# Two-layer gated experts with a top network: the last task's step of the second layer also by seven products for eight

## The chip, the cores and the metric

The kernel runs on one core of a Trainium2 chip. The metric is the device time of one execution in microseconds (us). Three runs of the kernel before gave 1971.4, 1971.68 and 1971.82 us. Engines are named as in the profile: PE does the matrix products, PEld is its loading of weights, ACT is ScalarE, DVE is VectorE, POOL is GpSimd (it issues gathers and adding transfers), SP is SyncE (it issues the loads).

## The reference, cut to what matters

For 1024 rows, five table look-ups give five inputs of 1024 numbers. Two layers of ten experts follow (two for each of four tasks, two shared), then a small top network.

```python
def _ple_layer(x, W, b, Gw, Gb, Gsw=None, Gsb=None):
    xe = x[:, EXPERT_IN_IDX, :]
    eo = jax.nn.relu(jnp.einsum('bed,edh->beh', xe, W) + b)
    gates = jax.nn.softmax(jnp.einsum('btd,tdk->btk', x[:, :T, :], Gw) + Gb, axis=-1)
    sel_eo = eo[:, SEL, :]
    task_out = jnp.einsum('btk,btkh->bth', gates, sel_eo)
    ...
h = _ple_layer(inputs, W0, b0, G0w, G0b, Gs0w, Gs0b)
z = _ple_layer(h, W1, b1, G1w, G1b).reshape(B, -1)
h = jnp.maximum(jnp.concatenate([z, dense_ctx], axis=1) @ W_top1 + b_top1, 0.0)
h = jnp.maximum(h @ W_top2 + b_top2, 0.0)
y = h @ W_top3
```

The second layer gives an output for each of the four tasks, and each is a sum of four expert outputs weighted by gates. All is 32-bit floating point.

## The kernel before, in words

The batch is worked in two halves of 512 rows; rows are columns of every matmul. A *unit* is one 128-wide strip of outputs of one expert: the 1024 inputs are eight strips, and for each strip three matmuls of 512 columns are made, weights high x input high, weights low x input high, weights high x input low (L531 to L533). So a unit has 24 matmuls. ACT makes the high parts of weights (`w_hi`, L874) and inputs (`act_hi`, L893), DVE the low parts (`w_lo`, L1313; `act_lo`, L1325), each in a ring of two units. ACT also evacuates each unit's bank with bias and ReLU (L878), and DVE multiplies by gates and adds (L1440 to L1449).

A *step* is 16 units: both experts of a task, or both shared ones. In a half, PE does these steps in order: shared and task 0 to 3 of layer one, shared and task 0 to 3 of layer two. From layer two's second task on, a *tower* of four units follows each step; it multiplies the output of the task before by a part of the top network's weights. The last step, of task 3, is followed by two towers, of task 2 and of task 3.

Two steps of a half are *paired*: layer two's shared step (five pairs) and task 2's (four pairs, `PAIRED_TASK`). There two units, 256 outputs x 1024 inputs x 512 rows, are taken as 2 x 2 blocks and done with seven block products instead of eight (L657). A product is 4 strips x 3 matmuls of 256 columns. For that, four *mixes* of the input's blocks are made once a step: DVE makes the sum in a temporary (L1613 to L1619), ACT its high part (L945), DVE its low part (L1627). And each pair needs four sums of weight blocks. DVE makes three (`w_sum`, L1589, L1594, L1601). The third is made by POOL, with a transfer that adds one block of the loaded weights into another in place (`third_sums`, L502): it is the weight of the fifth product, and ACT waits for it (`sum_q3`) before it takes that block's high part (L935, `quad`). A paired task step begins with four plain units, then come four pairs, then four plain units.

The mixes of task 2 lie in two places that are free by then: the input rows that held the shared output (`x_mix_b`) and those of task 0's output (`x_mix_0`).

POOL runs its own program in order. For the second half it gathers five inputs (L520), 16 gathers each, into the same places of SBUF in which the first half's outputs lie. Each group of four waits until PE has finished a unit whose number stands in a table (`begin`). DVE then *turns* the gathered rows (L1524) at places that a second table sets (`turns`). Before the second half's gathers POOL does the nine adding transfers of the first half's two paired steps.

Nothing is scheduled by a planner: each engine's order is written out by hand, and semaphores join them. Every engine is in order, so that what stands behind a waiting instruction waits too.

Of the kernel before, what the change touches and what calls it, by code (L numbers as in the profile page):

```python
# [66 lines left out]
PAIRED, PLAIN, TPAIRED, PAIRED_TASK = 5, 4, 4, 2  # L67
# [9 lines left out]
def build(nc, ids, dense, tbl_0, tbl_1, tbl_2, tbl_3, tbl_4, w0_first, w0, w1, w_top, w_top2,  # L77
# [6 lines left out]
    with ctx:  # L84
# [11 lines left out]
        def here():  # L96
# [38 lines left out]
        x_mix_b, x_mix_0 = (nc.alloc_sbuf_tensor_at(name, [P, 2, KT // 2, N], f32r, offset=slots_at + t * KT * N * 4)  # L135
                                     for name, t in (("x_mix_b", T), ("x_mix_0", 0)))
# [125 lines left out]
        def pairs_of(h, t=None):  # L262
# [3 lines left out]
            m0 = h * (PAIRED + TPAIRED)  # L266
            tmps = (prod[:, :, :], eo_b[:, 0:2, :])
            if t is None:
                first, second = x_mix_a, x_mix_b
                mixes = (mixed(first, 1), mixed(first, 0), mixed(second, 1), mixed(second, 0))  # L270
                return Pairs(2 * h, h, U0 + U_SH1, e0 + (T + 1) * STEP, PAIRED, m0, True, tuple(top), mixes, tmps,
                             {1: 1, 2: 2, 4: 3, 6: 4})
            first, second = x_mix_b, x_mix_0
            mixes = (mixed(first, 0), mixed(first, 1), mixed(second, 0), mixed(second, 1))
            return Pairs(2 * h + 1, h, U0 + U_T1N + (t - 1) * (STEP + MT1), e0 + (T + 2 + t) * STEP, TPAIRED,
                         m0 + PAIRED, False, (gps[0], gps[1], main[0], main[1]), mixes, tmps,
# [72 lines left out]
        def _(sp):  # L349
# [68 lines left out]
            for h in range(HALVES):  # L418
# [21 lines left out]
                sp.wait_ge(mix_lo, 4 * (2 * h + 1))  # L440
# [25 lines left out]
        def _(pool):  # L466
            pool.wait_ge(idx0_in, 16)
            for bt in range(NBT):
# [11 lines left out]
                      0: [last1 + u for u in (4, 5, 6, 7)],  # L480
                      1: [last1 + u for u in (8, 9, 10, 11)],
# [22 lines left out]
            for h in range(HALVES):  # L504
                if h:
                    third_sums(pairs_of(0))
                    third_sums(pairs_of(0, PAIRED_TASK))
# [15 lines left out]
            for t in (None, PAIRED_TASK):  # L523
# [4 lines left out]
        def _(pe):  # L528
# [306 lines left out]
            for h in range(HALVES):  # L835
# [17 lines left out]
                for t in range(T - 2):  # L853
                    if t + 1 == PAIRED_TASK:
# [6 lines left out]
                plain_step(u, e, s)  # L861
# [8 lines left out]
        def _(act):  # L870
# [314 lines left out]
            def tower_slots(U, V, off, S, chunk, needs=None, last=False, x=False, R=None):  # L1185


                for j in (1, 2):
                    act.wait_ge(unit_done, U + j)
                    split_hi((j + 1) % 2, (off + j + 1) % RAW, V + (off + j + 1) // RAW)  # L1190
                    if R:
# [10 lines left out]
                if R:  # L1202
                    mix_hi_of(R, 4, 3)
                    mix_hi_of(R, 3, 4)
# [13 lines left out]
            for h in range(HALVES):  # L1218
# [34 lines left out]
                for n in range(T - 1):  # L1253
                    t, Sn, Pn, Ut, Vt = n + 1, S + 1 + n * 2, Pb + 8 + n * 8, Un + n * both, Vn + n * (both // RAW)
                    R = pairs_of(h, t) if t == PAIRED_TASK else None
# [3 lines left out]
                    else:  # L1259
# [5 lines left out]
                                R=pairs_of(h, t + 1) if t + 1 == PAIRED_TASK else None)  # L1265
# [27 lines left out]
        def _(dve):  # L1293
# [98 lines left out]
            def tasks_gates(J, Pb):  # L1392
# [7 lines left out]
                dve.wait_ge(mix_lo, 4 * (2 * (Pb // PAIRS) + 1))  # L1400
# [397 lines left out]
            for n in range(KT):  # L1798
# [14 lines left out]
                     {"A": {1: [(1, 1, 0), (1, 1, 1)], 2: [(1, 1, 2), (1, 1, 3)],  # L1813
                            **{j: [(1, 2, j // 2 - 2)] for j in (4, 6, 8, 10)}},
# [3 lines left out]
            for h in range(HALVES):  # L1818
# [46 lines left out]
                for n in range(T - 1):  # L1865
                    t, Sn, Ut, Vt = n + 1, S + 1 + n * 2, Un + n * both, Vn + n * (both // RAW)
                    Pn = Pb + 8 + n * 8
                    R = pairs_of(h, t) if t == PAIRED_TASK else None
# [4 lines left out]
                    else:  # L1873
                        step(Ut, Vt, off, ops, x=turns[h].get("L", {}) if n == T - 2 else {})
                    left = change(Ut + STEP, Vt + STEP // RAW, off, Sn + 1, (t - 1) * KT, ops, more=left)
                    if t + 1 == PAIRED_TASK:
                        coming = pairs_of(h, t + 1)
                        tower_slots(Ut + STEP, Vt + STEP // RAW, off, Sn + 2, (t + 1) * KT,
                                    then=lambda j: mixes_at_tower(coming, t + 1, Pn, j))
                    else:  # L1880
                        parts_of = {1: left[:3], 2: left[3:]}
                        tower_slots(Ut + STEP, Vt + STEP // RAW, off, Sn + 2, (t if n == T - 2 else t + 1) * KT,
                                    then=lambda j: run(parts_of.get(j, ())))
                more = h + 1 < HALVES
                U = Un + (T - 1) * both
                if more:
                    tower_slots(U, U // RAW, off, steps(h + 1)[0], 4 * KT, x=True)
# [79 lines left out]
```

## Time and profile before

| what | value |
|---|---|
| median of three runs | 1971.68 us |
| the profiled execution | 1971.53 us |
| its span, first to last instruction | 1969.7 us |
| granted TensorE clock over the span | 1.000 of full |
| PE busy | 1962.8 us, 100% |
| DVE busy | 1474.3 us, 75% |
| ACT busy | 768.0 us, 39% |
| POOL busy | 196.1 us, 10% |

Some 1.8 us of an execution lie outside the span. Matmuls are pipelined: a row of PE shows a matmul as longer than the distance to the next one, so the pace is read from the distance of two starts.

### The profile page before, as it was taken

The numbers are of one execution on the slowest core, as the hardware profiler recorded it, in microseconds if no ns is written. First come the engines' busy times: TensorE is split into PE (matmuls) and PEld (weight loads), VectorE is DVE, ScalarE is ACT, GpSimd is POOL, SyncE is SP. The second block draws the span as 40 slices with busy tenths as digits, with TensorE's granted clock in tenths as the row PEclk, the third lists the DMA queues.
The fourth block names the chain that finished last, engine by engine and source line by source line (L and its number), as shares of the span: only waits on it lengthen the run. The fifth ranks groups of instructions, "written<-read, shape, count | busy, mean of one in ns | idle before, by whom it ended". The sixth has DMA issues, their size and how long they took to land.

```text
span 1969.7 us, 26535 instructions
## 1 busy us (share of the span) xinstructions
PE 1962.8 (100%) x9560; PEld 1633.8 (83%) x9560; DVE 1474.3 (75%) x1546; ACT 768.0 (39%) x1094; POOL 196.1 (10%) x174
## 2 busy tenths in 40 slices
PE   9999999999999999999999999999999999999999
PEld 8878878888888888888878788788888888898887
DVE  6488988899656668867555888898985666688664
ACT  3333233335533335433434233323354332454333
POOL 5630000000000000057033000000000000000000
PEclk9999999999999999999999999999999999999999
DMA  6543323333432323355244423233243323243321
GB/s 229 171 157 109 128 96 134 123 101 103 132 112 96 117 96 116 124 177 174 96 147 134 131 91 136 92 128 128 96 116 110 123 95 123 92 124 122 117 96 43
DMA packets 71583, 238.25 MB, mean 121 GB/s; under 512 B 9684, under 2 KB 11100, under 8 KB 71496
## 3 DMA queue, kind: packets, MB, share of 16 engines
q1 hardware_dynamic: 60520, 210.16, 32.3%
q0 software_dynamic: 10528, 26.75, 5.0%
q8 instruction: 47, 0.77, 0.2%
q14 instruction: 40, 0.33, 0.0%
q10 hardware_dynamic: 448, 0.24, 0.0%
HBM read 230.27 MB, written 1.08 MB: 117 GB/s over the span
## 4 chain that ended last, share of the span: by engine, by line
PE 98%; DVE 1%; DMA 0%; issue 0%; ACT 0%; POOL 0%
PE main L531 26%; PE main L533 26%; PE main L532 26%; PE top L657 4%; PE top L533 3%; PE top L531 3%; PE top L532 3%; PE gps L657 2%; PE main L657 2%; PE gps L584 1%; PE gps L596 1%; DMA eo_sh<-in_tbl,idx 0%; DVE w_lo L1572 0%; PE gps L571 0%; DVE x_mix_b L1627 0%
## 5 line engine op out<-in xcount | busy, mean ns | idle before, releaser
L531 PE MATMUL main<-act_hi,w_hi 128*128 128x512 f32 (+1 forms) x2280 | 887.8, 389 | 0.6 <-DVE w_lo L1313 0.6
L532 PE MATMUL main<-act_lo,w_hi 128*128 128x512 f32 (+1 forms) x2280 | 886.3, 389 | 0.0
L533 PE MATMUL main<-act_hi,w_lo 128*128 128x512 f32 (+1 forms) x2280 | 886.2, 389 | 0.0
L874 ACT ACTIVATE w_hi<-raw 128x1024 fp32r<-128x1024 f32 (+1 forms) x320 | 337.4, 1055 | 1022.3 <-PE main L533 932.1
L1313 DVE TENSOR_TENSOR w_lo<-raw,w_hi 128x1024 fp32r<-128x1024 f32 (+1 forms) x320 | 389.1, 1216 | 401.9 <-ACT w_hi L874 400.1
L531 PEld LDWEIGHTS main<-act_hi,w_hi 128*128 128x128 f32 x2280 | 427.9, 188 | 97.2 <-issue 7.4
L533 PEld LDWEIGHTS main<-act_hi,w_lo 128*128 128x128 f32 x2280 | 428.0, 188 | 89.0
L532 PEld LDWEIGHTS main<-act_lo,w_hi 128*128 128x128 f32 x2280 | 428.0, 188 | 88.2
L1449 DVE TENSOR_TENSOR slots<-slots,prod 128x1024 f32<-128x1024 f32 (+1 forms) x202 | 245.0, 1213 | 5.6
L520 POOL DMA_INDIRECT slots<-in_tbl,idx x144 | 173.4, 1204 | 247.6 <-PE main L533 127.3
L1325 DVE TENSOR_TENSOR act_lo<-slots,act_hi 128x512 fp32r<-128x512 f32 x216 | 132.8, 683 | 0.5 <-ACT act_hi L1138 0.3
L893 ACT ACTIVATE act_hi<-slots 128x512 fp32r<-128x512 f32 x208 | 119.4, 624 | 6.6 <-DVE slots L1449 4.2
L531 PE MATMUL top<-act_hi,w_hi 128*128 128x512 f32 x264 | 102.7, 389 | 0.0
L532 PE MATMUL top<-act_lo,w_hi 128*128 128x512 f32 x264 | 102.7, 389 | 0.0
L533 PE MATMUL top<-act_hi,w_lo 128*128 128x512 f32 x264 | 102.7, 389 | 0.0
L1442 DVE TENSOR_TENSOR prod<-eo_sh,gate_b 128x1024 f32<-128x1024 f32 x72 | 87.8, 1220 | 1.7
L878 ACT ACTIVATE slots<-main,fixed 128x512 f32<-128x512 f32 x120 | 80.4, 670 | 10.3 <-PE gps L584 10.3
L1449 DVE TENSOR_TENSOR slots<-slots,eo_b 128x1024 f32<-128x1024 f32 x64 | 78.3, 1223 | 5.5 <-DVE eo_b L1442 0.5
L878 ACT ACTIVATE eo_b<-main,fixed 128x512 f32<-128x512 f32 x120 | 80.6, 672 | 3.8 <-DVE slots L1449 2.4
L502 POOL DMA_DIRECT2D raw<-raw x18 | 16.2, 899 | 636.3 <-DVE w_sum L1589 636.3
L1572 DVE TENSOR_TENSOR w_lo<-raw,w_hi 128x512 fp32r<-128x512 f32 x90 | 61.6, 688 | 23.9 <-ACT w_hi L935 23.9
L1440 DVE SCALAR_TENSOR_TENSOR prod<-eo_sh,gate_b 128x1024 f32<-128x1024 f32 x64 | 77.9, 1218 | 0.8 <-DMA gate_b<-tasks_dram 0.3
(187 smaller groups left out, 1520.6 us busy)
## 6 DMA issues: line engine op xcount, KB each, us to landing
raw<-in_w SPq DMA_DIRECT2D x304, 512.0 KB, 3.4
gate_b<-tasks_dram SPq DMA_DIRECT2D x32, 512.0 KB, 4.9
raw<-in_w_top SPq DMA_DIRECT2D x32, 512.0 KB, 3.4
raw<-in_w_first SPq DMA_DIRECT2D x16, 512.0 KB, 4.0
raw<-raw POOLq DMA_DIRECT2D x18, 256.0 KB, 3.6
gate_b<-tasks_dram SPq DMA_DIRECT2D x16, 256.0 KB, 5.1
slots<-in_tbl,idx POOLq DMA_INDIRECT x144, 3.4
gate_b<-gates_dram SPq DMA_DIRECT2D x2, 512.0 KB, 4.0
```

The costliest lines, as they stand in the source:

```text
L520: pool.indirect_dma_start(x_rows(t)[:, at:at + D // Q4], None, tables[t].rearrange("v (q n) -> (v q) n", q=Q4), bass.IndirectOffsetOnAxis( ...
L531: nc.tensor.matmul(dst, lhs_hi, rhs_hi, start=start, stop=False)
L532: nc.tensor.matmul(dst, lhs_hi, rhs_lo, start=False, stop=False)
L533: return nc.tensor.matmul(dst, lhs_lo, rhs_hi, start=False, stop=stop)
L657: mm = nc.tensor.matmul(bank, wk[:, w], x[:, k, :], start=first and c == 0, stop=k == KT // 2 - 1 and c == 2, skip_group_check=True)
L874: nc.scalar.activation(w_hi[0:parts, slot, 0:cols], raw[0:parts, rawslot, 0:cols], ACT.Copy)\
L878: nc.scalar.activation(dst, src, ACT.Relu, bias=bias).then_inc(evac_done, 1)
L893: nc.scalar.activation(dst, src, ACT.Copy).then_inc(act_hi_rdy, 1)
L1313: nc.vector.tensor_tensor(w_lo[0:parts, slot, 0:cols], raw[0:parts, rawslot, 0:cols], w_hi[0:parts, slot, 0:cols], ALU.subtract).then_inc( ...
L1325: nc.vector.tensor_tensor(lo, src, hi, ALU.subtract).then_inc(act_lo_rdy, 1)
L1442: ins = nc.vector.tensor_tensor(dst, src, gate(j)[:, 0:strips, :], ALU.mult)
L1449: ins = nc.vector.tensor_tensor(dst, dst, x, ALU.add)
```

## The change

Task 3's step of the second layer, in both halves, is paired too: units 4 to 11 become four pairs of seven products. Its mixes lie in task 0's place, which task 2's mixes have used before, and in task 1's, which is free once task 1's tower has its input. So they are made later than task 2's: the first sum before the last step's input is handed over, the others after it, in the first units of the step itself (`deferred`, `both_at_tower`). The gathers and turns of the next half that used those places go later: task 0's gathers from units 4 to 7 of the step to units 12 to 15, task 1's from units 8 to 11 to the first tower behind it. The turns of the shared input go from the step to the towers, and those of task 0, 1 and 2 stand in the next half's first step. On POOL the four adding transfers of the new pairs stand between the shared input's gathers and task 0's.

On DVE, around the end of task 1's tower and the beginning of task 3's step of the first half, the kernel before has this (L1313 splits a unit's weights, L1325 the step's input, the first gating operation is L1442):

```order
L1449 TENSOR_TENSOR slots<-slots,eo_b 128x1024
L1313 TENSOR_TENSOR w_lo<-raw,w_hi 128x1024
L1325 TENSOR_TENSOR act_lo<-slots,act_hi 128x512 x8
L1313 TENSOR_TENSOR w_lo<-raw,w_hi 128x1024 x4
L1442 TENSOR_TENSOR slots<-slots,gate_b 128x1024
```

Nothing but the splits of four units' weights stands between the input's split and the first gating there. The changed kernel has this at the same place (its L1318 and L1330 are L1313 and L1325 of before; L1618 to L1624 are the mixes' sums, L1632 their low parts):

```order
L1318 TENSOR_TENSOR w_lo<-raw,w_hi 128x1024
L1618 TENSOR_TENSOR prod<-slots 128x1024
L1330 TENSOR_TENSOR act_lo<-slots,act_hi 128x512 x8
L1318 TENSOR_TENSOR w_lo<-raw,w_hi 128x1024
L1620 SCALAR_TENSOR_TENSOR eo_b<-prod,slots 128x1024
L1632 TENSOR_TENSOR x_mix_51<-prod,x_mix_51 128x4x256
L1622 SCALAR_TENSOR_TENSOR prod<-eo_b,slots 128x1024
L1632 TENSOR_TENSOR x_mix_51<-eo_b,x_mix_51 128x4x256
L1624 TENSOR_TENSOR eo_b<-slots 128x1024
L1318 TENSOR_TENSOR w_lo<-raw,w_hi 128x1024
L1632 TENSOR_TENSOR x_mix_52<-prod,x_mix_52 128x4x256
L1632 TENSOR_TENSOR x_mix_52<-eo_b,x_mix_52 128x4x256
```

Five operations now stand between the weights of the step's second unit and those of its third, and two more ahead of the fourth's.

On ACT, at the same place, before (L893 takes the input's high parts, L878 evacuates):

```order
L893 ACTIVATE act_hi<-slots 128x512 x8
L874 ACTIVATE w_hi<-raw 128x1024 x2
L878 ACTIVATE slots<-main,fixed 128x512
L874 ACTIVATE w_hi<-raw 128x1024
L878 ACTIVATE slots<-main,fixed 128x512
```

The first unit's evacuation follows the third unit's weights at once. Now, at the same place on ACT (L947 takes a mix's high part), there is this:

```order
L895 ACTIVATE act_hi<-slots 128x512 x8
L876 ACTIVATE w_hi<-raw 128x1024
L947 ACTIVATE x_mix_51<-prod 128x4x256
L947 ACTIVATE x_mix_51<-eo_b 128x4x256
L876 ACTIVATE w_hi<-raw 128x1024
L947 ACTIVATE x_mix_52<-prod 128x4x256
L947 ACTIVATE x_mix_52<-eo_b 128x4x256
L880 ACTIVATE slots<-main,fixed 128x512
```

The step's first evacuation now stands behind the high parts of all four mixes.

On POOL, before, from the first half's gathers to the end:

```order
L520 DMA slots<-in_tbl,idx 128x256 x64
L491 DMA w_sum<-raw 128x512
L493 DMA w_sum<-raw 128x512
L502 DMA raw<-raw 128x512 x9
L520 DMA slots<-in_tbl,idx 128x256 x80
```

All 80 gathers of the second half stand in one run behind the nine adding transfers. Now POOL has, over the same stretch:

```order
L522 DMA slots<-in_tbl,idx 128x256 x64
L491 DMA w_sum<-raw 128x512
L493 DMA w_sum<-raw 128x512
L502 DMA raw<-raw 128x512 x9
L522 DMA slots<-in_tbl,idx 128x256 x16
L502 DMA raw<-raw 128x512 x4
L522 DMA slots<-in_tbl,idx 128x256 x64
```

The 16 gathers of the shared input stand ahead of the four new adding transfers.

```diff
-PAIRED, PLAIN, TPAIRED, PAIRED_TASK = 5, 4, 4, 2
+PAIRED, PLAIN, TPAIRED, PAIRED_TASKS = 5, 4, 4, (2, 3)
...
-            first, second = x_mix_b, x_mix_0
+            first, second = {2: (x_mix_b, x_mix_0), 3: (x_mix_0, x_mix_1)}[t]
...
                      {T: [last1 + u for u in (0, 1, 2, 3)],
-                      0: [last1 + u for u in (4, 5, 6, 7)],
-                      1: [last1 + u for u in (8, 9, 10, 11)],
+                      0: [last1 + u for u in (12, 13, 14, 15)],
+                      1: [last1 + STEP + u for u in (0, 1, 2, 3)],
...
                 for t in X_ORDER[h]:
+                    if h and t == 0:
+                        third_sums(pairs_of(0, 3))
...
-                plain_step(u, e, s)
+                paired_task(pairs_of(h, T - 1), s)
...
                     split_hi((j + 1) % 2, (off + j + 1) % RAW, V + (off + j + 1) // RAW)
+                    if t == 3 and j == 1:
+                        mix_hi_of(R, 4, 3)
+                        mix_hi_of(R, 3, 4)
                     dest_wait(dest, j - 1)
                     evacuate(main[(j - 1) % 2][:, :], dest(j - 1), bias(j - 1))
...
                 if R:
-                    mix_hi_of(R, 4, 3)
-                    mix_hi_of(R, 3, 4)
+                    for which, sums in ((1, 1), (2, 2)) if deferred else ((4, 3), (3, 4)):
+                        mix_hi_of(R, which, sums)
...
+                        def both_at_tower(j):
+
+                            run({1: left[:3], 2: left[3:]}.get(j, ()))
+                            if j == 3:
+                                dve.wait_ge(pair_done, Pn + 8)
+                                mix_of(coming, 0, 3 * KT)
+                            if j == 5:
+                                mix_of(coming, 1, 3 * KT)
+                                mix_rest(coming, 1)
+                                mix_of(coming, 2, 3 * KT)
+                                mix_rest(coming, 2)
+                                mix_of(coming, 3, 3 * KT)
...
+                            if j == 5 and not h:
+                                turn_rows(1, T, 0)
+                                turn_rows(1, T, 1)
...
+                        if j in (1, 2):
+                            turn_rows(1, T, j + 1)
```

## Rows read from the trace of the kernel before

**Rows 1.** The page: engines' busy time, the chain's shares, one group of DVE.
```profile
PE 1962.8 (100%) x9560; PEld 1633.8 (83%) x9560; DVE 1474.3 (75%) x1546; ACT 768.0 (39%) x1094; POOL 196.1 (10%) x174
...
PE 98%; DVE 1%; DMA 0%; issue 0%; ACT 0%; POOL 0%
...
L1572 DVE TENSOR_TENSOR w_lo<-raw,w_hi 128x512 fp32r<-128x512 f32 x90 | 61.6, 688 | 23.9 <-ACT w_hi L935 23.9
```

**Rows 2.** Timeline of PE, task 2's pairs: start, us, operation [idle before <-releaser].
```profile
768.90 0.28 PE L657 MATMUL gps<-act_hi,w_hi 128*128 128x256 f32 x1
...
809.10 0.28 PE L657 MATMUL main<-x_mix,w_lo 128*128 128x256 f32 x1
809.68 0.47 PE L531 MATMUL main<-act_hi,w_hi 128*128 128x512 f32 x1 [0.30 <-DVE w_lo L1313]
```

**Rows 3.** Timeline of ACT, beginning of task 3's step, first half.
```profile
854.02 1.04 ACT L874 ACTIVATE w_hi<-raw 128x1024 fp32r<-128x1024 f32 x1
858.92 1.06 ACT L874 ACTIVATE w_hi<-raw 128x1024 fp32r<-128x1024 f32 x1 [3.86 <-PE main L533]
859.89 0.67 ACT L878 ACTIVATE slots<-main,fixed 128x512 f32<-128x512 f32 x1
864.36 1.06 ACT L874 ACTIVATE w_hi<-raw 128x1024 fp32r<-128x1024 f32 x1 [3.80 <-PE main L533]
```

**Rows 4.** Timeline of DVE, end of task 1's tower, first half.
```profile
849.21 1.23 DVE L1313 TENSOR_TENSOR w_lo<-raw,w_hi 128x1024 fp32r<-128x1024 f32 x1 [1.75 <-ACT w_hi L874]
850.35 4.90 DVE L1325 TENSOR_TENSOR act_lo<-slots,act_hi 128x512 fp32r<-128x512 f32 x8
855.17 1.23 DVE L1313 TENSOR_TENSOR w_lo<-raw,w_hi 128x1024 fp32r<-128x1024 f32 x1
```

**Rows 5.** Timeline of DVE, mixes of task 2 in the tower before, first half.
```profile
739.56 1.22 DVE L1615 SCALAR_TENSOR_TENSOR eo_b<-prod,slots 128x1024 f32<-128x1024 f32 x1
740.69 1.22 DVE L1627 TENSOR_TENSOR x_mix_b<-prod,x_mix_b 128x1024 fp32r<-128x1024 f32 x1
741.95 1.22 DVE L1617 SCALAR_TENSOR_TENSOR prod<-eo_b,slots 128x1024 f32<-128x1024 f32 x1
```

**Rows 6.** Timeline of ACT, a mix's high part, then weights of task 2's first pair.
```profile
740.81 1.06 ACT L945 ACTIVATE x_mix_b<-eo_b 128x1024 fp32r<-128x1024 f32 x1 [2.50 <-DVE eo_b L1615]
...
769.10 0.63 ACT L935 ACTIVATE w_hi<-w_sum 128x512 fp32r<-128x512 f32 x1 [3.71 <-PE main L533]
...
771.03 0.61 ACT L935 ACTIVATE w_hi<-raw 128x512 fp32r<-128x512 f32 x1
771.98 0.47 ACT L964 ACTIVATE slots<-gps,fixed 128x256 f32<-128x256 f32 x1 [0.33 <-PE gps L657]
```

**Rows 7.** Timeline of POOL, first half: an adding transfer, then gathers.
```profile
761.51 0.85 POOL L502 DMA_DIRECT2D raw<-raw  x1 [244.78 <-DVE w_sum L1589]
...
854.29 1.91 POOL L520 DMA_INDIRECT slots<-in_tbl,idx  x1 [59.05 <-DVE act_lo L1325]
...
857.80 0.95 POOL L520 DMA_INDIRECT slots<-in_tbl,idx  x1 [0.31 <-issue]
...
873.32 1.97 POOL L520 DMA_INDIRECT slots<-in_tbl,idx  x1 [0.30 <-issue]
...
876.85 1.61 POOL L520 DMA_INDIRECT slots<-in_tbl,idx  x1 [0.30 <-issue]
```

**Rows 8.** Landing of task 2's four adding transfers, first half.
```profile
DMA to landing us min/median/max: 3.6/4.0/5.1
```

**Rows 9.** Timeline of DVE, task 3's first gating: first half, then second half.
```profile
873.24 1.22 DVE L1440 SCALAR_TENSOR_TENSOR prod<-eo_sh,gate_b 128x1024 f32<-128x1024 f32 x1
874.50 1.23 DVE L1449 TENSOR_TENSOR slots<-slots,prod 128x1024 f32<-128x1024 f32 x1
...
1849.96 1.22 DVE L1440 SCALAR_TENSOR_TENSOR prod<-eo_sh,gate_b 128x1024 f32<-128x1024 f32 x1
1851.21 1.23 DVE L1449 TENSOR_TENSOR slots<-slots,prod 128x1024 f32<-128x1024 f32 x1
```

More of the change, by code:

```diff
@@ L522, in _ @@
                                 bass.IndirectOffsetOnAxis(ap=idx[:, c:c + 1], axis=0)).then_inc(x_in[bt], 16)
-            for t in (None, PAIRED_TASK):
+            for t in (None, *PAIRED_TASKS):
                 third_sums(pairs_of(1, t))
@@ L1183, in stored, with tower_slots @@
                 act.wait_ge(y_out, 16 * (h + 1))
-            def tower_slots(U, V, off, S, chunk, needs=None, last=False, x=False, R=None):
+            def tower_slots(U, V, off, S, chunk, needs=None, last=False, x=False, R=None, deferred=False):
                 for j in (1, 2):
@@ L1190, in tower_slots @@
                     split_hi((j + 1) % 2, (off + j + 1) % RAW, V + (off + j + 1) // RAW)
-                    if R:
+                    if R and R.count and not deferred:
                         mix_hi_of(R, j, j)
@@ L1873, in _ @@
                     else:
-                        step(Ut, Vt, off, ops, x=turns[h].get("L", {}) if n == T - 2 else {})
+                        step(Ut, Vt, off, ops)
                     left = change(Ut + STEP, Vt + STEP // RAW, off, Sn + 1, (t - 1) * KT, ops, more=left)
-                    if t + 1 == PAIRED_TASK:
+                    if t + 1 == 2:
                         coming = pairs_of(h, t + 1)
@@ L1879, in _, with after_last @@
                                     then=lambda j: mixes_at_tower(coming, t + 1, Pn, j))
[L1880 to L1883 removed]
+                    elif t + 1 == 3:
+                        coming = pairs_of(h, t + 1)
+                        def both_at_tower(j):
[9 more added lines that the diff above has]
+                                mix_of(coming, 3, 3 * KT)
+                        tower_slots(Ut + STEP, Vt + STEP // RAW, off, Sn + 2, (t + 1) * KT, then=both_at_tower)
+                    else:
+                        def after_last(j):
+                            run({1: left[:3], 2: left[3:]}.get(j, ()))
+                            if j == 5 and not h:
+                                turn_rows(1, T, 0)
+                                turn_rows(1, T, 1)
+                        tower_slots(Ut + STEP, Vt + STEP // RAW, off, Sn + 2, t * KT, then=after_last)
                 more = h + 1 < HALVES
@@ L1886, in _, with turns_of_first @@
                 if more:
-                    tower_slots(U, U // RAW, off, steps(h + 1)[0], 4 * KT, x=True)
+                    def turns_of_first(j):
+                        if j in (1, 2):
+                            turn_rows(1, T, j + 1)
+                    tower_slots(U, U // RAW, off, steps(h + 1)[0], 4 * KT, x=True, then=turns_of_first)
             for m in range(MT1 - 2):
```

31 lines of the change are left out of this document (16 added, 15 removed).

## The prediction

> **What bounds the kernel now.** I read the page first: PE is busy for 1962.8 of 1969.7 us, and the chain that ended last is 98% PE [rows 1]. So only two things count: how long PE's own work is, and where it has to wait. DVE's 75% and ACT's 39% say nothing by themselves. Second I read PE's timeline over a step that is already paired, task 2's, as the model of what task 3's becomes. From 768.90 to 809.10 there are the starts of 336 matmuls, so 0.12 us from one to the next, 28 products without a gap, and behind the pairs PE waits once, for the low part of the next weights [rows 2]. Third, the same stretch of task 3's step on ACT, DVE and POOL, to see when each could have the new work done [rows 3 to 7]. Times below are on the trace's clock in the first half; the second half repeats the pattern, without the gathers. All are of one execution of 1971.53 us; the median of the runs shown, 1971.68, is 0.15 above it.
>
> **What PE saves.** A plain unit takes 5.44 us: ACT sees the ends of two at 858.92 and 864.36 [rows 3]. Eight units are 43.5 us. Four pairs are 4 x 7 products of 12 matmuls, 336 x 0.12 = 40.3 us [rows 2], and as nothing waits in between, in task 2 the sums of weights, high and low parts and joins are all hidden behind PE. That saves 3.2 us in each half. Behind the last pair PE stands from 809.22 to 809.68, 0.46 us, and the new pairs end in the same order of work: left are 2.74 us a half.
>
> **What the mixes cost at the step's beginning.** DVE splits the last weights of the tower at 849.21 and begins on the input's low parts 1.14 later, at 850.35; the weights after those start 4.82 later [rows 4]. One mix sum now stands ahead of the input, so it starts at 851.49 and the second unit's weights at 856.31, done at 857.54, still ahead of their use at 858.7. Then, with the distances of task 2's mixes (1.13 from an operation to one that does not need it, 1.26 where the next waits for it, [rows 5]): second sum 857.45, low part 858.58, third sum 859.84, low part 860.97, fourth sum 862.23, done 863.45. The third unit's weights follow from 863.4 to 864.6. ACT holds the step's first evacuation behind the fourth mix's high part: that starts 0.03 after its sum [rows 5, 6], at 863.48, the evacuation 0.97 later and lasts 0.67 [rows 3], to 865.12. PE wants the evacuated bank for the third unit at 864.2, as ACT starts 0.2 after PE's boundary (769.10 against 768.90, [rows 2, 6]). With 0.1 for the hand-over PE waits 1.1 us. Bounds: nothing, if ACT's and DVE's chain runs 1 us shorter than in task 2's tower; 2.3, if each of its six steps takes 0.2 longer. I take 1.1 in each half. The two low parts left, 2.4 us, and the fourth unit's weights fit before that unit, 5.44 after the third.
>
> So a half gains 3.2 - 0.46 - 1.1 = 1.64 us, if the new pairs have their weights in time; both halves 3.3.
>
> **What POOL costs in the first half.** This is the large term. The fifth product's weights need the adding transfer on POOL. Its order puts the shared input's 16 gathers ahead of it, and these begin only when the tower ends, at 854.29 [rows 7]. In the kernel before they end at 878.46 (876.85 + 1.61, [rows 7]). One takes 0.95 us when DVE rests. If DVE is at work when it starts, it waits: the one at 873.32 ends 1.97 later, which is 0.83 after the end of the DVE operation from 873.24 to 874.46 [rows 7, 9]. To the next gather it is 0.30. In the kernel before, DVE rests for most of this stretch. Now mixes, weights and the first gating fill it from 849 to 869 and again from 870.5. Put one by one against the DVE times above (each gather ends 0.82 after the operation it meets, or 0.95 after its own start), the fourth gather ends at 861.9, the eighth at 869.4, the twelfth at 875.1, the sixteenth at 880.7. The adding transfer is issued at 881.0 and lands 4.0 later (3.6 to 5.1, [rows 8]): 885.0.
>
> When is it wanted? The pairs begin at 864.2 + 1.1 + 2 x 5.44 = 876.2. In task 2 ACT takes the fifth product's weights at 771.03, 2.1 after the pairs' start [rows 2, 6]: here at 878.3. ACT is in order, so from then on it stands, with it the two copies out of PSUM that the fifth product needs too. From 885.0 ACT needs weights, copy, weights, copy, 0.61 + 0.47 + 0.61 + 0.47 = 2.2 us [rows 6]: PE can go on at 887.2 instead of 876.2 + 4 x 1.44 = 881.9. That is 5.3. DVE, which stood as well, then has a low part, a gating operation, a weight sum and a low part before the sixth product, 0.69 + 1.22 + 0.69 + 0.69 = 3.3 (tiles of 128x512 and 128x1024, [rows 1, 5]), which is about 0.6 more than PE leaves it there. Sum 5.9 us, in the first half alone; in the second POOL has no gathers and issues the transfer as soon as its weight sum is made, as at 761.51 [rows 7].
>
> Bounds: no cost, if the gathers keep 0.95 + 0.30. The last four wait for the step's third unit, done at 870.9, and end at 875.9; the transfer lands by 880 and ACT gets through before PE needs it. At the other end every gather meets DVE for its whole length: 2.27 us each until DVE runs dry at 880.6, after that 1.25; the last ends at 886.5, the transfer lands at 891.9, and the cost is 12.2 + 0.6.
>
> Here a rule can be weighed. In the first half the gating at 873.24 and 874.50 ran beside gathers, in the second the same two operations at 1849.96 and 1851.21 without any: 1.26 against 1.25 apart [rows 9]. A gather that waits for DVE does not hold DVE up in turn. The Trainium skill, SBUF — State Buffer, section "SBUF: two separate sides", says that the port pair shared by VectorE and GpSimd is locked exclusively, and that whichever comes second fully blocks. The trace agrees for the gather, 1.97 against 0.95 us, and not for DVE. Held both ways, it makes the time of the second part of the third rival.
>
> **What costs nothing.** The gathers of tasks 0 and 1 go behind the pairs: 32 of them, 1.25 to 2.27 us each, 40 to 73 us, with four units and two towers, 12 x 5.44 = 65 us, before the next half and one more step before their rows are split. DVE rests there for most of each unit. If that cover failed, a turn would hold weights in the next half's first step, some us once. The turns that move (128x1024, so some 1.2 us by [rows 5], an estimate) meet one weight split and one gating operation a unit: 3.6 of 5.44 us.
>
> **The sum.** 1971.53 - 2 x 1.64 + 5.9 = 1974.1 on the profile's execution, 1974.3 on the median. A measurement of this kernel tells 0.2%, 3.9 us, from no change.
>
> **The rivals.**
> 1. The transfer is in time after all (gathers at their quick pace). For it: the gather at 857.80 took 0.95 us [rows 7]. Against: DVE rested then. 1971.68 - 3.3 = 1968.4, within 0.2%.
> 2. The mixes are hidden too (DVE's and ACT's chain a microsecond shorter): 1971.68 - 2 x 2.74 = 1966.2, faster. Against it stands the hand-written order, five DVE operations and four ACT ones in less than two units.
> 3. Slower: the gathers meet DVE for nearly whole operations. It decides on POOL, from the point at which the sixteenth gather ends after 882.0 (3.3 - 7.2 = -3.9), as each us there is one on PE. Its middle, an end at 885, costs 10.2: 1978.6. For it: with operations 1.13 apart and a gather's 0.83 + 0.30, the next gather starts just as an operation does, and waits it out; my replay escaped that at four or five places by less than 0.1 us. Its second part is that a gather holds DVE up as well: six of them, 0.82 each, delay the mixes and PE's third unit by 4.9 us in the first half, while the transfer's loss stays near 5.9: 1971.68 - 3.3 + 4.9 + 5.9 = 1979.2. Against that stand the equal distances 1.26 and 1.25 [rows 9].
> 4. The change doesn't do what it says: the products come no quicker than the units. Against it stand task 2's 0.12 us. Time 1971.7 or above.
>
> **How the numbers follow.** Forecast 0.43, rival 1 0.18, rival 2 0.10, rival 3 0.25 (0.04 of it for its second part), rival 4 and the unforeseen 0.04. The forecast's own range is 1971.5 to 1976.8, since the gathers' end is good to some 2 us; about a quarter of it lies above 1975.6. Faster 0.11 (rival 2). Slower 0.39: rival 3, a quarter of the forecast, some of 4. Within 0.2% 0.50. The range for 8 in 10 reaches from rival 1 to the middle of rival 3: 1968.0 to 1979.0.
>
> **What would show it.** In the profile after: products 0.12 us apart in task 3's step, both halves; PE's waits with two new ones, before the third unit for ACT's evacuation, about 1 us in both halves, and at the first pair's fifth product, some 5 us, in the first half alone; POOL's rows with 16 gathers, the last ending near 881, and then the adding transfer. Wrong would be: the transfer landing before 880, a third unit that starts on time, or a wait in the next half's first step.

## The result, and the profile after

The changed kernel takes 1979.38 us (median of six runs, 1978.59 to 1980.74) against 1971.71 (1971.40 to 1971.99) of the kernel before: ratio 1.004, 95% interval 1.0029 to 1.0051, so 7.7 us slower. The profiled execution took 1980.74, 9.2 above the profiled one of before; it is the slowest of the six, 1.4 above their median.

The page, lines that answer to [rows 1]:

```profile
PE 1960.0 (99%) x9848; PEld 1644.2 (83%) x9848; DVE 1531.2 (77%) x1642; ACT 798.1 (40%) x1166; POOL 208.8 (11%) x182
...
PE 96%; DVE 1%; POOL 1%; issue 1%; DMA 1%; ACT 0%; ACTq 0%; DVEq 0%; POOLq 0%
```

PE is busy 2.8 us less, but its share of the chain fell from 98 to 96%, and POOL, at 0% before, has 1%. What PE waited for (us in total, times, longest):

```profile
PE main L659 <- ACT slots L969: 6.4, 1, 6.4
PE main L659 <- issue: 2.7, 2, 1.7
PE main L533 <- ACT slots L880: 1.7, 2, 0.8
```

Three lines that the kernel before does not have. The timeline of PE shows where they stand (start, us, operation, idle before):

```profile
865.41 0.50 PE L533 MATMUL main<-act_hi,w_hi 128*128 128x512 f32 x1 [0.84 <-ACT slots L880]
...
881.16 0.48 PE L659 MATMUL main<-x_mix,w_hi 128*128 128x256 f32 x2 [1.70 <-issue]
...
883.99 0.28 PE L659 MATMUL gps<-act_hi,w_lo 128*128 128x256 f32 x1
890.68 0.77 PE L659 MATMUL main<-x_mix,w_hi 128*128 128x256 f32 x2 [6.42 <-ACT slots L969]
891.25 0.41 PE L659 MATMUL main<-x_mix,w_lo 128*128 128x256 f32 x1
...
891.89 0.41 PE L659 MATMUL main<-x_mix,w_lo 128*128 128x256 f32 x1
...
894.73 0.28 PE L659 MATMUL gps<-act_lo,w_hi 128*128 128x256 f32 x1
...
927.46 0.47 PE L533 MATMUL main<-act_hi,w_hi 128*128 128x512 f32 x1 [0.30 <-DVE w_lo L1318]
...
1850.91 0.50 PE L533 MATMUL main<-act_hi,w_hi 128*128 128x512 f32 x1 [0.84 <-ACT slots L880]
...
1861.93 0.28 PE L659 MATMUL gps<-act_hi,w_hi 128*128 128x256 f32 x1
...
1866.01 0.47 PE L659 MATMUL main<-x_mix,w_hi 128*128 128x256 f32 x2 [1.05 <-issue]
...
1903.59 0.28 PE L659 MATMUL main<-x_mix,w_lo 128*128 128x256 f32 x1
1904.18 0.47 PE L533 MATMUL main<-act_hi,w_hi 128*128 128x512 f32 x1 [0.30 <-DVE w_lo L1318]
```

A lateness here is the distance of two starts less the usual one, so a little more than the idle time in brackets; what stands behind the plus sign is what the first matmul after the wait loses as well. At 865.41 and 1850.91 the third unit is 1.00 + 0.11 late. At 881.16 and 1866.01 the third product is 1.25 to 1.9 late, in both halves. At 890.68 the fifth product is 6.6 late, in the first half alone (in the second the seventh is 0.2 late, at 1871.97); then three matmuls take 0.64 us (891.25 to 891.89, a row of two matmuls between them left out) instead of 0.36. From 890.68 to 894.73 there are 19 matmuls; at 0.12 they would need 2.3 us and took 4.05, so 1.8 are lost. The second half's pairs run from 1861.93 to 1903.71: 41.8 us, less some 1.5 of waits, are the 40.3 of 336 x 0.12.

The slow matmuls are the clock. Three stretches (length; busy time and count of PE, PEld, DVE, ACT, POOL; then PEclk, the granted clock as a share of full; the last two columns are DMA's share and GB/s):

```profile
853.00:887.70 34.70, 28.73 (x148) 24.12 (x146) 25.64 (x29) 13.14 (x19) 26.94 (x17) 1.00 0.51 154
887.70:894.50 6.80, 3.81 (x18) 3.85 (x19) 4.88 (x8) 3.91 (x8) 0.88 (x1) 0.50 0.24 39
894.50:930.00 35.50, 35.20 (x283) 34.60 (x283) 27.82 (x42) 19.77 (x37) 3.40 (x4) 1.00 0.47 149
```

While PE stood (from 884.3 to 890.7) the granted clock fell to 0.50, the lower of its two levels, 1.2 GHz, and it came back to full at 894.5 with PE at work again. So the wait cost its own 6.6 us and then 1.8 more.

The account, in us (minus is a gain):

| term | predicted, half 1 / 2 | measured, half 1 / 2 |
|---|---|---|
| pairs instead of units | -3.2 / -3.2 | -3.2 / -3.2 |
| behind the last pair | 0.46 / 0.46 | 0.54 / 0.54 |
| third unit | 1.1 / 1.1 | 1.1 / 1.1 |
| third product | 0 / 0 | 1.9 / 1.3 |
| fifth product | 5.9 / 0 | 6.6 / 0 |
| seventh product | 0 / 0 | 0 / 0.2 |
| lower clock | 0 / 0 | 1.8 / 0 |
| sum | 4.3 / -1.6 | 8.7 / -0.1 |

These are 8.7 of the 9.2 us between the two profiled executions. The medians differ by 7.7; the third product's term is the one that changes from execution to execution, as the last table of the experiments shows.

**What made the fifth product late.** POOL, first half; the groups left out are gathers too:

```profile
854.54 6.45 POOL L522 DMA_INDIRECT slots<-in_tbl,idx  x1 [59.07 <-DVE act_lo L1330]
861.28 2.02 POOL L522 DMA_INDIRECT slots<-in_tbl,idx  x1 [0.30 <-issue]
...
864.86 1.96 POOL L522 DMA_INDIRECT slots<-in_tbl,idx  x1 [0.30 <-PE main L535]
...
884.09 0.95 POOL L522 DMA_INDIRECT slots<-in_tbl,idx  x1 [0.30 <-issue]
885.03 1.01 POOL L502 DMA_DIRECT2D raw<-raw  x1
```

The first gather took 6.45 us; the same one took 1.91 in the kernel before [rows 7]. The fourth (864.86) ended at 866.82, the sixteenth at 885.04, and behind it the adding transfer was issued at 885.03 and landed 3.4 later. ACT had stood for it:

```profile
863.73 1.06 ACT L947 ACTIVATE x_mix<-eo_b 128x1024 fp32r<-128x1024 f32 x1 [1.33 <-DVE eo_b L1624]
864.70 0.67 ACT L880 ACTIVATE slots<-main,fixed 128x512 f32<-128x512 f32 x1
...
888.55 0.63 ACT L937 ACTIVATE w_hi<-raw 128x512 fp32r<-128x512 f32 x1 [9.71 <-DMA raw<-raw]
...
889.97 0.47 ACT L969 ACTIVATE slots<-main,fixed 128x256 f32<-128x256 f32 x1
```

The last row is the evacuation that PE's row at 890.68 names; PE goes on 2.1 us behind ACT's start at 888.55. The two rows at the top are the third unit's: the fourth mix's high part, and behind it the evacuation.

**What made the third product late.** DVE, first half, then the two rows of the second that answer:

```profile
851.74 4.90 DVE L1330 TENSOR_TENSOR act_lo<-slots,act_hi 128x512 fp32r<-128x512 f32 x8
856.55 1.22 DVE L1318 TENSOR_TENSOR w_lo<-raw,w_hi 128x1024 fp32r<-128x1024 f32 x1
857.69 1.22 DVE L1620 SCALAR_TENSOR_TENSOR eo_b<-prod,slots 128x1024 f32<-128x1024 f32 x1
858.82 1.22 DVE L1632 TENSOR_TENSOR x_mix<-prod,x_mix 128x1024 fp32r<-128x1024 f32 x1
860.07 1.23 DVE L1622 SCALAR_TENSOR_TENSOR prod<-eo_b,slots 128x1024 f32<-128x1024 f32 x1
...
863.61 1.26 DVE L1318 TENSOR_TENSOR w_lo<-raw,w_hi 128x1024 fp32r<-128x1024 f32 x1
864.79 1.21 DVE L1632 TENSOR_TENSOR x_mix<-prod,x_mix 128x1024 fp32r<-128x1024 f32 x1
865.93 1.21 DVE L1632 TENSOR_TENSOR x_mix<-eo_b,x_mix 128x1024 fp32r<-128x1024 f32 x1
...
871.72 1.23 DVE L1447 TENSOR_TENSOR slots<-slots,gate_b 128x1024 f32<-128x1024 f32 x1 [2.85 <-DMA gate_b<-tasks_dram]
873.59 1.23 DVE L1445 SCALAR_TENSOR_TENSOR prod<-eo_sh,gate_b 128x1024 f32<-128x1024 f32 x1 [0.64 <-DMA gate_b<-tasks_dram]
...
880.38 0.68 DVE L1577 TENSOR_TENSOR w_lo<-w_sum,w_hi 128x512 fp32r<-128x512 f32 x1
...
1856.07 1.23 DVE L1447 TENSOR_TENSOR slots<-slots,gate_b 128x1024 f32<-128x1024 f32 x1 [1.73 <-DMA gate_b<-tasks_dram]
1858.44 1.22 DVE L1445 SCALAR_TENSOR_TENSOR prod<-eo_sh,gate_b 128x1024 f32<-128x1024 f32 x1 [1.15 <-DMA gate_b<-tasks_dram]
```

DVE is in order, and its first gating waits for the gates, 2.85 + 0.64 us in the first half; the third product's low part (880.38) is queued behind it. SP issues the gates late, behind a weight load that must wait for a place in the ring:

```profile
864.94 0.33 SPq L355 DMA_DIRECT2D raw<-in_w  x1
...
865.80 1.37 SPq L384 DMA_DIRECT2D gate_b<-tasks_dram  x3
```

These three loads landed 5.8 to 7.5 us after their issue. The place in the ring is freed by the split of the third unit's weights, and the mixes have put that back: it starts at 863.61 here and at 860.09 in the kernel before, where the gates are issued at 862.24.

### The profile page after: what moved, and what is told of

Same layout as the page of the kernel before. It is cut to its first block, busy times and chain, and to the rows that moved or that the text cites. A ratio compares the mean times of both kernels' runs of the same rounds, so it can differ in the third digit from the quotient of the medians.

```text
span 1978.7 us, 27335 instructions
## 1 busy us (share of the span) xinstructions
PE 1960.0 (99%) x9848; PEld 1644.2 (83%) x9848; DVE 1531.2 (77%) x1642; ACT 798.1 (40%) x1166; POOL 208.8 (11%) x182
## 4 chain that ended last, share of the span: by engine, by line
PE 96%; DVE 1%; POOL 1%; issue 1%; DMA 1%; ACT 0%; ACTq 0%; DVEq 0%; POOLq 0%
PE main L533 24%; PE main L534 24%; PE main L535 24%; PE top L659 4%; PE gps L659 4%; PE main L659 4%; PE top L533 3%; PE top L535 3%; PE top L534 3%; POOL slots L522 1%; PE gps L586 1%; PE gps L598 1%; DVE w_lo L1318 0%; DMA eo_sh<-in_tbl,idx 0%; DVE act_lo L1330 0%
## 5 line engine op out<-in xcount | busy, mean ns | idle before, releaser
L533 PE MATMUL main<-act_hi,w_hi 128*128 128x512 f32 (+1 forms) x2152 | 838.5, 390 | 2.9 <-ACT slots L880 1.7
L534 PE MATMUL main<-act_lo,w_hi 128*128 128x512 f32 (+1 forms) x2152 | 836.5, 389 | 0.0
L535 PE MATMUL main<-act_hi,w_lo 128*128 128x512 f32 (+1 forms) x2152 | 836.5, 389 | 0.0
L876 ACT ACTIVATE w_hi<-raw 128x1024 fp32r<-128x1024 f32 x304 | 320.3, 1054 | 934.0 <-PE main L535 842.2
L1318 DVE TENSOR_TENSOR w_lo<-raw,w_hi 128x1024 fp32r<-128x1024 f32 x304 | 369.5, 1216 | 325.0 <-ACT w_hi L876 324.2
L533 PEld LDWEIGHTS main<-act_hi,w_hi 128*128 128x128 f32 x2152 | 403.9, 188 | 96.2 <-issue 8.3
L535 PEld LDWEIGHTS main<-act_hi,w_lo 128*128 128x128 f32 x2152 | 404.0, 188 | 83.6
L534 PEld LDWEIGHTS main<-act_lo,w_hi 128*128 128x128 f32 x2152 | 404.0, 188 | 82.8
L1330 DVE TENSOR_TENSOR act_lo<-slots,act_hi 128x512 fp32r<-128x512 f32 x216 | 133.1, 685 | 0.5 <-ACT act_hi L1143 0.3
L1577 DVE TENSOR_TENSOR w_lo<-raw,w_hi 128x512 fp32r<-128x512 f32 x130 | 88.7, 689 | 37.4 <-ACT w_hi L937 37.4
L937 ACT ACTIVATE w_hi<-raw 128x512 fp32r<-128x512 f32 x130 | 80.9, 623 | 28.0 <-PE main L535 16.2
```

The lines of the kernel that those rows point to most:

```text
L533: nc.tensor.matmul(dst, lhs_hi, rhs_hi, start=start, stop=False)
L534: nc.tensor.matmul(dst, lhs_hi, rhs_lo, start=False, stop=False)
L535: return nc.tensor.matmul(dst, lhs_lo, rhs_hi, start=False, stop=stop)
L876: nc.scalar.activation(w_hi[0:parts, slot, 0:cols], raw[0:parts, rawslot, 0:cols], ACT.Copy)\
L1318: nc.vector.tensor_tensor(w_lo[0:parts, slot, 0:cols], raw[0:parts, rawslot, 0:cols], w_hi[0:parts, slot, 0:cols], ALU.subtract).then_inc( ...
L1330: nc.vector.tensor_tensor(lo, src, hi, ALU.subtract).then_inc(act_lo_rdy, 1)
```

## The experiments

My theory: two separate waits, one of POOL's order (gathers ahead of the adding transfer), one of SP's order (gates behind weights), and the clock as a consequence of the first. Rivals: that gathers and DVE's new work harm each other wherever they stand; that the moves of tasks 0 and 1 cost something; that pairs are no gain in this step. The first five kernels take one thing each, the next two put them together, the last two size the wait.

**Sums first.** Task 3's adding transfers stand ahead of all gathers of the next half:

```diff
                     third_sums(pairs_of(0, 2))
+                    third_sums(pairs_of(0, 3))
                 for t in X_ORDER[h]:
-                    if h and t == 0:
-                        third_sums(pairs_of(0, 3))
```

> The changed kernel, but POOL issues the four adding transfers of task 3's pairs ahead of all gathers of the next half. Theory (the transfer stands behind 16 gathers): PE's wait of 6.6 us at the first pair's fifth product in the first half falls to 0.2 or less, and the slow matmuls behind it (0.21 us apart, 2.0 us lost) go with it; the third product's waits (1.9 and 1.2 us) and the third unit's (1.1 in each half) stay. Time 1979.4 - 6.4 - 2.0 = 1971.0. Rival (the transfer is late by itself, on its way through the DMA engines): the wait stays, 1979. Rival for the slow matmuls (they come from the pairs' operands, not from the wait): they stay, 1973.

Measured 1970.61 (1969.89 to 1971.81), ratio 0.9995, interval 0.9986 to 1.0005: 8.8 us below the changed kernel. POOL's timeline of this run (its lines are numbered one lower):

```profile
869.07 0.86 POOL L502 DMA_DIRECT2D raw<-raw  x1 [73.64 <-DVE w_sum L1593]
...
904.09 1.07 POOL L521 DMA_INDIRECT slots<-in_tbl,idx  x1 [0.30 <-issue]
```

The transfer is issued 16 us earlier, as soon as its weight sum is made; the fifth product is on time (the seventh is 0.2 late, in both halves), the clock stays full. The gathers begin 50 us later and nothing waits for them. POOL's order is the cause of the large term and of the clock's. One part of the expectation missed: the third product's waits did not stay, they fell to 0.9 and 0.2 us; the last table of this section says why. The same run shows what the gathers do to DVE. Two of its operations, with no gather beside them or between:

```profile
856.49 1.22 DVE L1317 TENSOR_TENSOR w_lo<-raw,w_hi 128x1024 fp32r<-128x1024 f32 x1
...
863.55 1.22 DVE L1317 TENSOR_TENSOR w_lo<-raw,w_hi 128x1024 fp32r<-128x1024 f32 x1
```

They start 7.06 us apart, with five operations between them. In the changed kernel, with gathers from 854.54 to 863.30, the same two (856.55 and 863.61) are 7.06 apart as well.

**Gates early.** SP issues task 3's gates behind the fifth unit's weights instead of the seventh's:

```diff
...
-                unit(src, first + early, (off + early) % RAW, U + early)
+                for c in range(early, STEP // 2):
+                    unit(src, first + c, (off + c) % RAW, U + c)
...
-                             more=next_half if h + 1 < HALVES else None)
+                             more=next_half if h + 1 < HALVES else None, early=RAW + 1)
```

> The changed kernel, but in task 3's step SyncE issues the gate loads behind the load of the fifth unit's weights, not behind the seventh's, which waits for the split of the third unit. Theory (DVE's first gating waits for the gates, and the low parts of the third product's weights stand behind it): the third product's waits go in both halves; in the second half that is 1.3 us, in the first the fifth product's wait grows by what the third's loses, as the gathers' end sets it. Time 1978.0. Rival (the waits add): both gains count, 1976.2. Rival (the gates do not matter, DVE has too much to do): nothing moves, 1979.4.

Measured 1978.26 (1977.45 to 1978.69), ratio 1.0034, interval 1.0021 to 1.0046. The third product is on time in both halves. The time is the expected one (1978.0), but in part by luck: in the first half it did not come about as I had said. POOL's row and the stretch of the wait in this run (columns as above):

```profile
883.00 1.01 POOL L503 DMA_DIRECT2D raw<-raw  x1
```

```profile
884.50:894.70 10.20, 6.03 (x28) 6.06 (x29) 6.46 (x10) 4.44 (x9) 0.88 (x1) 0.50 0.49 108
```

I had expected the fifth product's wait to grow by the 1.9 us that the third's loses. With the gating done sooner, the gathers behind it end sooner, the transfer is issued at 883.00 instead of 885.03, and the wait grows only from 6.6 to 6.9. But PE is at half clock for 10.2 us instead of 6.8, and the slow matmuls cost 2.7 us instead of 1.8. Why the clock stays low longer here is not shown. From the first start of the pairs to the last, the first half gains 0.6 us in the two profiled executions (49.8 against 50.5) and the second 1.5.

**The moves alone.** The kernel before, with the gathers and turns of tasks 0 and 1 moved as in the change, and no pairs in task 3:

```diff
-                      0: [last1 + u for u in (4, 5, 6, 7)],
-                      1: [last1 + u for u in (8, 9, 10, 11)],
+                      0: [last1 + u for u in (12, 13, 14, 15)],
+                      1: [last1 + STEP + u for u in (0, 1, 2, 3)],
...
```

> The kernel before, task 3's step plain as it was, with the change's later gathers and turns of the next half alone. Theory (they hide under PE): 1971.7 within 0.5 us, and no new wait on PE. Rival (part of the loss of 7.7 us is in the next half's first step, where now twelve turns stand instead of eight): up to 1975, with PE waits between 985 and 1080 us.

Measured 1971.54 (1971.40 to 1971.77), ratio 1.0, interval 0.999 to 1.0009. The moves cost nothing.

**Gathers one unit later.** The shared input's four groups wait for units 1 to 4 of the step instead of 0 to 3:

```diff
-                     {T: [last1 + u for u in (0, 1, 2, 3)],
+                     {T: [last1 + u for u in (1, 2, 3, 4)],
```

> The changed kernel, but each group of the shared input's gathers starts one unit (5.44 us) later. Theory: the last gather ends 3 to 5.4 us later than 885.0, PE's wait at the fifth product grows by as much, to 9.6 to 12 us, and the matmuls behind it are slow as before or for longer: 1982.5 to 1986. Rival (the wait does not come from the gathers): 1979.4.

Measured 1978.92 (1978.38 to 1979.33), ratio 1.0037, interval 1.0023 to 1.0051. This expectation missed: I had expected all that follows to move back with the start. POOL's timeline:

```profile
859.81 1.07 POOL L522 DMA_INDIRECT slots<-in_tbl,idx  x1 [64.49 <-PE main L535]
...
884.45 1.01 POOL L502 DMA_DIRECT2D raw<-raw  x1
```

Begun 5.3 us later, the first gather ends at 860.88 against 860.99, and the transfer is issued 0.6 sooner. So most of the 6.45 us of the first gather in the changed kernel is waiting: started at either time, it ends at 860.9, some 1.0 us behind the end of the same DVE operation. The adding transfer still stands behind 16 gathers, and the wait at the fifth product is the same 6.6.

**Gathers sooner.** The same four groups begin when task 2's pairs end, 44 us sooner:

```diff
-                     {T: [last1 + u for u in (0, 1, 2, 3)],
+                     {T: [last1 + u for u in (-8, -7, -6, -5)],
```

> The changed kernel with POOL's order as it is, but the shared input's gathers begin when task 2's pairs end (near 809) instead of when the tower after that step ends (854). Theory (what counts is when the sixteenth gather ends): all 16 are done before 850, the adding transfer is issued as soon as its weight sum is made, near 869, the fifth product's wait and the slow matmuls go: 1970.6, as with the sums first. Rival (gathers beside task 2's gating slow DVE there, and a new wait on PE comes up between 809 and 850): 1972 or more.

Measured 1970.89 (1969.68 to 1971.76), ratio 0.9995, interval 0.9986 to 1.0004. Gathers from 810.9 to 835.6, the transfer at 869.85, the fifth product on time (the seventh 0.2 late), no new wait where the gathers are now. So the gathers do no harm in themselves, nor the pairs: either order frees the transfer, and 8.5 to 8.8 us come back.

**Sums first and gates early**, the two edits above together:

> The changed kernel with the adding transfers first and the gate loads behind the fifth unit's weights. Theory: the third product's waits (0.9 and 0.2 us with the sums first alone) and the fifth's 0.2 go as well; left are the third unit's 1.1 and 0.46 behind the last pair, in each half. 1970.6 - 1.5 = 1969.1, faster than before by 2.4. Rival (the gates, loaded earlier, take the weights' place on the DMA engines and a plain unit waits): 1970.6 or more.

Measured 1968.74 (1968.57 to 1969.34), ratio 0.9985, interval 0.9976 to 0.9994. PE keeps the third unit's 1.1 and 0.54 behind the last pair, and no other wait in the step (the 0.2 that the expectation puts at the fifth product was the seventh's, and it is gone too). -6.4 + 2 x 1.65 = -3.1 by the account, -2.9 measured.

**All three**: besides, ACT evacuates the first unit ahead of the fourth mix's high part:

```diff
                     if t == 3 and j == 1:
                         mix_hi_of(R, 4, 3)
-                        mix_hi_of(R, 3, 4)
                     dest_wait(dest, j - 1)
                     evacuate(main[(j - 1) % 2][:, :], dest(j - 1), bias(j - 1))
+                    if t == 3 and j == 1:
+                        mix_hi_of(R, 3, 4)
```

> As the one with sums first and gates early, and in task 3's step ACT evacuates the first unit ahead of the fourth mix's high part instead of behind it. Theory (both ACT's evacuation and DVE's split of the third unit's weights hold PE, and DVE's is only 0.5 us the earlier): PE's wait before the third unit falls from 1.1 to 0.7 us in each half; 1969.1 - 0.8 = 1968.3. Rival (the evacuation alone holds it): it falls to 0.1, 1967.1.

Measured 1967.90 (1967.53 to 1968.33), ratio 0.9981, interval 0.9972 to 0.9990: 3.7 us below the kernel before, 11.5 below the changed one, the best of all. PE's row of the third unit in the second half:

```profile
1838.94 0.39 PE L535 MATMUL main<-act_hi,w_lo 128*128 128x512 f32 x1
1839.72 0.47 PE L533 MATMUL main<-act_hi,w_hi 128*128 128x512 f32 x1 [0.40 <-DVE w_lo L1319]
```

The wait falls from 1.00 to 0.55 in each half, and what ends it now is the unit's low part on DVE.

**Fourteen and twelve gathers ahead.** The adding transfers stand behind 14, then behind 12 of the 16 gathers; the number below is 14 or 12:

```diff
-                    if h and t == 0:
-                        third_sums(pairs_of(0, 3))
...
                         for s in range(Q4):
+                            if h and t == T and bt * Q4 + s == 14:
+                                third_sums(pairs_of(0, 3))
```

> The changed kernel with 14 of the 16 gathers ahead of the adding transfers, 2 behind them. Theory: the transfer is issued 2.5 us earlier, at 882.5, and PE's wait at the fifth product falls from 6.6 to 4.1 us. For the clock: if it falls by itself whenever PE rests for some us, matmuls behind the wait are slow here too, for about as long, 1979.4 - 2.5 = 1976.9; if it takes the longer rest, they are not, 1974.9.

> As the changed kernel, but task 3's adding transfers stand behind 12 of the shared input's 16 gathers on POOL instead of behind all 16. In the run with 14 ahead the transfer was issued at 882.41 and the fifth product waited 4.7 us; in the one with all 16 at 885.03 and 6.6 us. Theory (the wait is set by where the transfer stands in POOL's order, some 1.25 us a gather, and the clock falls only behind a long wait): the transfer is issued near 880, the fifth product waits 1.5 to 3 us, the granted clock stays at full speed in the step (no matmuls 0.21 us apart), and the time is 1972.5 to 1974, 3.6 us or more below the run with 14 ahead, of which 2.0 are the clock. Rival (any wait of this place makes the clock fall): the same wait, then again some 20 matmuls 0.21 us apart, and 1974.5 to 1976. Second rival (POOL's order is not what counts, the gathers simply spread over the same time): issued near 882, a wait above 4 us and 1976 to 1978.

Measured 1977.52 (1975.09 to 1978.23), interval of the ratio 1.0017 to 1.0036, and 1972.79 (1971.49 to 1973.67), 0.9996 to 1.0016. First POOL and PE with 14 ahead (two views), then the same with 12:

```profile
882.41 1.01 POOL L502 DMA_DIRECT2D raw<-raw  x1
```

```profile
888.66 0.77 PE L659 MATMUL main<-x_mix,w_hi 128*128 128x256 f32 x2 [4.51 <-ACT slots L969]
```

```profile
879.23 1.01 POOL L502 DMA_DIRECT2D raw<-raw  x1
```

```profile
884.89 0.48 PE L659 MATMUL main<-x_mix,w_hi 128*128 128x256 f32 x2 [1.42 <-ACT slots L969]
```

Each gather less brings the issue forward by 1.3 to 1.6 us, and the wait goes 6.6, 4.7, 1.6 (for 14 I had expected 4.1). With 14 ahead the clock falls again (0.50 from 886.6 to 893.4 in the profiled run, where the slow matmuls cost 2.2 us), with 12 it stays full, so the last two gathers are worth 4.7 us by the medians while the wait shrinks by 3.1. A part of the difference is the third product's, which is 0.8 later in the trace with 14 ahead. With 14 ahead the runs lie unusually far apart, 3.1 us; those under 1976.3 show a mean clock of 0.999, the others 0.998. The trace is of one of the slower, so how much the clock cost in the faster ones is not shown.

**How late the third product is.** Six traces have the gates issued behind the seventh unit's weights. DVE's idle time for the gates and the lateness of the third product in each (us):

| run | idle for gates, half 1 / 2 | third product late, half 1 / 2 |
|---|---|---|
| changed kernel | 3.5 / 2.9 | 1.9 / 1.3 |
| sums first | 2.5 / 1.7 | 0.9 / 0.2 |
| gathers one unit later | 3.1 / 1.7 | 1.5 / 0 |
| gathers sooner | 2.8 / 1.8 | 1.2 / 0.1 |
| 14 ahead | 3.7 / 2.0 | 2.1 / 0.3 |
| 12 ahead | 2.9 / 1.8 | 1.3 / 0.1 |

In every half the product is late by about what DVE's idle time has above 1.6 us, and in the three runs with the gates early there is neither. So the gates are the cause in both halves. How long DVE idles for them differs from one trace to the next, and the 1.3 of the second half is the changed kernel's profiled execution alone. That this is why it lies 1.4 us above its median is likely but not shown, as the other five have no trace.

## Why the prediction was wrong

1979.38 lies 5.1 us above the forecast (1974.3) and 0.4 above the range for 8 in 10 (to 1979.0). Two terms stood at nothing, the third product and the clock, and one was too small, the replay of the gathers. By the prediction's own steps:

- **What PE saves** held: 3.2 us in each half, and the wait behind the last pair, 0.54 with the restart where I had 0.46.
- **What the mixes cost** held: 1.1 us in both halves, behind the same evacuation; my order of DVE's and ACT's rows was within 0.4 us (third unit's weights at 863.61, I had 863.4; evacuation at 864.70, I had 864.45).
- **"If the new pairs have their weights in time"** was a condition that I priced at nothing, and here a step was missing: 1.9 and 1.3 us in the profiled execution, 0.9 to 2.1 and 0 to 0.3 in the other traces with this order. I took the first gating from 870.5 as work and did not ask for its operand. In the kernel before it began at 872.11 without a wait (the rows of [rows 9] are its second and third operation); in the changed one its gates come late and the third product's low part stands behind it. The runs with the gates early have no such wait in either half.
- **What POOL costs** was the right mechanism at the right place, with one term mis-sized: the replay of the gathers. I had the fourth end at 861.9 and the sixteenth at 880.7; they ended at 866.82 and 885.04. Between these two I was right, 18.8 against 18.2 us. All of the error is in the first four, and most of it in the first, which took 6.45 us, where the prediction's rule lets a gather in 0.82 behind the operation that it meets. The transfer's issue followed as said (885.03), its landing was a little below my range (3.4; I had 3.6 to 5.1), and ACT's chain was as said (2.1, I had 2.2). Of the 4.3 us only a part reached PE: 6.6 for my 5.3, since the landing was 0.6 shorter and PE itself came to the fifth product 2.2 later, most of it by the third's wait. The 0.6 that I added behind it for DVE did not show, so that in the sum this term was 0.7 short (6.6 for 5.9), less than either of the two that stood at nothing.
- **The clock** was not in the sum: 1.8 us. I had priced a wait of 5.9 as 5.9 us, and PE worked at 0.50 of its clock behind one of 6.6.
- **What costs nothing** held: the run with the moves alone is 1971.54.
- **The rivals.** Closest was the third, in its first part, at 1978.6 with 0.25. Its sixteenth gather was to end at 885, and it did (885.04), by one long gather and not by many that meet whole operations. But that its time comes near is luck: its 10.2 us were to come from the gathers alone, each us on POOL one on PE; measured were 6.6 there, 1.8 from the clock, 3.2 from the gates. Its second part fell: beside gathers DVE's operations still stand 1.13 to 1.25 apart (856.55, 857.69, 858.82, 860.07), and the run with the sums first has the same distances without gathers.

On the first part a rule can be held against the rows once more. The gather of 854.54 passed the ends of a run of DVE operations at 856.64, 857.77 and 858.91 and ended 0.95 after the one at 860.04, the first in this stretch behind which the next row (860.07) does not overlap. It is 6.45 us in the three other runs with this order as well (gates early, 14 and 12 ahead), and no other gather for the second half is above 2.05 in any run. The Trainium skill, SBUF — State Buffer, section "SBUF: two separate sides", says that of a GpSimd operation and a VectorE operation of the kinds that it names, whichever starts first gets the shared port pair for the whole instruction; the rows agree that the gather is the one shut out, but not that it is let in behind the instruction that it met. That the missing gap is the reason is argued, not shown: the gather at 864.86 ended 0.82 behind the operation of 864.79, which ended at 866.00, though the next had begun at 865.93, and in the kernel before the same first gather ended at 856.20, 0.95 behind the end of the input's low parts at 855.25, though the next operation had begun at 855.17 [rows 4, 7]. Why the one waits for four operations and the other for one stays open.

## What to carry to other kernels

When an engine gets a new instruction for which a chain waits, list everything queued ahead of it on that engine, and as a bound price the first of it as if it waited out the whole stretch of busy time that it meets (one gather of 16 did so here, 6.45 us). Ask of each operation that now stands ahead of a wanted one when its operands arrive, even if nobody waited for it before. And a wait of TensorE of several microseconds is to be priced with the slow matmuls behind it (1.8 us behind 6.6 here); cure it by order (the transfer ahead of the bulk), since that took one moved line and gave back 8.8 us.

## What the chip showed that I had not expected

- A wait of 4.7, 6.6 or 6.9 us of PE ended at a granted clock of 0.50 (1.2 GHz); it was back at full when PE had begun again, at 894.5 in the changed kernel. The clock was low for 6.8 us with the first two and for 10.2 with the third. After 1.6 us at the fifth product (12 ahead) and 1.9 at the third the clock was still full. The Trainium skill, TensorE: Matmul & The Clock Gate, Part 1, gives two rates, 1.2 and 2.4 GHz, and says that the clock is set from how busy the engine has been of late; the trace agrees with the two levels. A matmul of 256 columns is 0.21 apart at the lower one and 0.12 at the upper.
- A gather issued from POOL can take 6.45 us beside DVE where it takes 0.95 alone, and starting it 5.3 us later ends it at the same time; DVE is not slowed by it (7.06 us between the same two operations with gathers and without).
- The issue of a load can be late because of an engine that has nothing to do with it: DVE's mixes moved the split that frees a place for weights by 3.5 us, and the gates behind those weights, on SP, went from 862.24 to 865.80.
